# Second layer norm by row tile, four buffers for exponentials, and row scales moved by a slot

**Profiler page.** The page is one execution under the profiler, slowest core; times in us unless marked ns, Lnnn a source line. Parts: engine busy times, 40 slices in busy tenths (PEclk is TensorE's granted clock), DMA queues, the critical chain, the costliest instruction groups (busy, mean ns, idle before and its releaser), DMA issues.

```text
span 1936.8 us, 52650 instructions
## 1 busy us (share of the span) xinstructions
PE 1606.4 (83%) x16642; PEld 1318.4 (68%) x16642; DVE 1360.0 (70%) x4049; ACT 1108.6 (57%) x3281; POOL 1241.2 (64%) x1515
## 2 busy tenths in 40 slices
PE   4999999478888888888888888888888888888876
PEld 3888888466666666666666666666666666666665
DVE  5556556467777777777777777777777777777765
ACT  4555555156566656665566566656655566566654
POOL 3343343257777777777777777777777777777755
PEclk9999999789899989998999899989998999899988
DMA  5444444246665656555555565555565555565645
GB/s 180 133 139 146 137 133 135 93 91 129 127 131 125 127 124 128 125 125 125 125 128 127 124 129 125 125 125 125 127 128 124 125 125 126 124 129 126 128 84 110
DMA packets 599200, 243.96 MB, mean 126 GB/s; under 512 B 545906, under 2 KB 562290, under 8 KB 599154
## 3 DMA queue, kind: packets, MB, share of 16 engines
q1 hardware_dynamic: 599154, 243.38, 54.9%
HBM read 75.52 MB, written 33.55 MB: 56 GB/s over the span
## 4 chain that ended last, share of the span: by engine, by line
PE 48%; POOL 8%; issue 8%; ACT 7%; DVE 7%; DMA 1%; POOLq 0%; DVEq 0%; ACTq 0%; SPq 0%
PE ps_g L1172 14%; PE ps_o L1223 11%; PE ps_s L1204 6%; PE ps_g L1246 6%; PE ps_g L1190 5%; ACT prob L933 4%; PE ps_g L1159 3%; POOL prob L855 2%; DVE h L1016 2%; POOL ot L860 2%; PE ps_r L1235 2%; POOL prob L850 2%; DVE a L1047 1%; ACT k L910 1%; DVE ot_raw L1075 1%
## 5 line engine op out<-in xcount | busy, mean ns | idle before, releaser
L855 POOL TENSOR_TENSOR prob<-prob 128x512 f16<-128x512 f32 x512 | 596.6, 1168 | 209.2 <-issue 174.1
L933 ACT ACTIVATE prob<-a,least 128x256 f32<-128x256 f32 x1024 | 510.1, 502 | 262.5 <-DVE least L1047 161.7
L1047 DVE CUSTOM_DVE_ANT_0 a<-ps_s,bias 128x256 f32<-128x256 f32 x1024 | 380.2, 418 | 38.3 <-PE ps_s L1204 29.2
L1172 PE MATMUL ps_g<-h2t,attn_hi 128*128 128x256 f32 x2048 | 338.4, 288 | 11.1 <-DVE x L995 10.6
L1055 DVE TENSOR_REDUCE nonzero<-a 128x2 f32<-128x512 f32 x512 | 344.9, 679 | 0.0
L1172 PEld LDWEIGHTS ps_g<-h2t,attn_hi 128*128 128x128 f32 x2048 | 282.3, 190 | 26.2 <-DVE x L995 18.1
L1223 PE MATMUL ps_o<-pt,v 128*32 128x256 f16 x6144 | 233.3, 311 | 50.4 <-DVE ot_raw L1075 36.4
L850 POOL TENSOR_SCALAR prob<-prob 128x512 f16<-128x512 f32 x256 | 158.7, 620 | 168.6 <-ACT prob L933 142.7
L1223 PEld LDWEIGHTS ps_o<-pt,v 128*32 128x32 bf16 x6144 | 171.9, 109 | 110.4 <-issue 81.1
L1246 PE MATMUL ps_g<-attn_hi,ot 128*128 128x512 f32 x512 | 171.7, 430 | 66.1 <-POOL ot L860 61.6
L1172 PE MATMUL ps_g<-h2t,attn_lo 128*128 128x256 f32 x1024 | 205.3, 282 | 0.0
(11 more groups left out here) (110 smaller groups left out, 2760.7 us busy)
## 6 DMA issues: line engine op xcount, KB each, us to landing
x_in<-in_x SPq DMA_DIRECT2D x32, 512.0 KB, 4.3
out_t_scratch<-out_t SPq DMA_DIRECT2D x32, 512.0 KB, 3.0
h<-in_x SPq DMA_DIRECT2D x32, 512.0 KB, 5.3
out_t<-out_t_scratch SPq DMA_DIRECT2D x32, 512.0 KB, 4.3
out<-result SPq DMA_DIRECT2D x64, 256.0 KB, 2.2
adj_t_in<-in_adj_t SPq DMA_DIRECT2D x32, 256.0 KB, 3.3
adj_in<-in_adj SPq DMA_DIRECT2D x32, 256.0 KB, 5.4
pt<-prob SPq DMA_TRANSPOSE x512, 3.1
```

The lines of the kernel that those rows point to most:

```text
L855: pool.tensor_tensor(prob16[:, h % 4, 1], prob[:, h % 2], prob16[:, h % 4, 0], ALU.subtract).then_inc(p_lo_ready, 1)
L933: op = act.activation(prob[:, h % 2, t], a[:, h % AS, t], ACT.Exp, bias=least[:, h % AS, t:t + 1], scale=-1.0, accum_out=row_sum[:, u, h / ...
L1047: op = dve.tensor_tensor_reduce(a[:, h % AS, t], ps_s[:, h % QUAD, t], bias[:, u, t], -1.0, BIG, ALU.add, ALU.min, least[:, h % AS, t:t + 1])
L1172: op = pe.matmul(ps_g[:, QK_BANK[t], w * N:(w + 1) * N], (attn_hi, attn_lo)[s][:, w * KT + k, t * P:(t + 1) * P], h2t[:, m, k], start=((s, ...
```

**Timings so far.**

| what | before |
|---|---|
| time, median of 3 | 1939.9 us (1938.92 to 1941.01) |
| profiled execution: own time, span | 1938.62 us, 1936.8 us |
| busy: PE, PEld, DVE, ACT, POOL | 83%, 68%, 70%, 57%, 64% |
| mean granted TensorE clock | 0.926 |
| L933 ACT exp, 128x256: mean of one, and its accumulator read | 502 ns, 190 ns |
| L941 ACT high part of odd heads, 128x512 | 632 ns |
| L850 POOL high part of even heads, 128x512 | 620 ns |
| L855 POOL low part, 128x512 | 1168 ns |
| from the `transpose_h2` of one graph in the chain to that of the next | 1044.92 to 1094.08 us: 49.16 us |

**Computes.**

```python
h = jnp.maximum(_layernorm(x, axis=-1), 0.0)
x = x + _L0_gnn_ref(h, adj, ...)            # expert product, adjacency product, batch norm, relu
h = jnp.maximum(_layernorm(x, axis=-1), 0.0)
# attention with 16 heads of 32 features, bias = adj + adj
q, k, v = split_heads(h @ Wq.T), split_heads(h @ Wk.T), split_heads(h @ Wv.T)
a = jnp.einsum('bhnd,bhmd->bhnm', q, k) * scale + bias
row_nonzero = jnp.any(a != 0, axis=-1, keepdims=True)
p = jax.nn.softmax(jnp.where(row_nonzero, a, -jnp.inf), axis=-1)
p = jnp.where(jnp.isnan(p), 0.0, p)
x = x + jnp.einsum('bhnm,bhmd->bhnd', p, v).transpose(0, 2, 1, 3).reshape(B, N, D) @ Wo.T
```

**Patch.** The constants that place the pieces move, `y_back` and the moments are issued for one row tile at a time, two small operations go from GpSimd to VectorE, ScalarE normalises both tiles, and GpSimd's order within a slot changes.

```diff
+PROBS = 4
-AT_Y = 4 + MID
+AT_Y = (4 + EARLY, 4 + MID)
+AT_ONE = 4
-AT_NORM = (5 + LATE, 5 + LATE)
-AT_H = (7 + MID, 7 + LATE)
+AT_NORM = (4 + LATE, 5 + MID)
+AT_H = (7 + LATE, 8 + MID)
-AT_INVERSE = (6, 13)
-AT_SPREAD = (8, 15)
-AT_OT = (9, 16)
-OUT = {..., "h0": (6 + MID, 7 + MID), "h1": (7 + EARLY, 7 + MID),
+AT_INVERSE = (5, 12)
+AT_SPREAD = (7, 14)
+AT_OT = (8, 16)
+OUT = {..., "h0": (8 + EARLY, 8 + EARLY), "h1": (8 + MID, 8 + MID),
...
-    prob = sb("prob", [P, 2, NT, N])
+    prob = sb("prob", [P, PROBS, NT, N])
...
     # GpSimd, normaliser: now (i, u, t), without the two tensor_scalar
-            pool.tensor_tensor(ln_scale[:], ln_tmp[:, 0], neg_half[:], ALU.pow).then_inc(pool_step, 1)
+            pool.tensor_tensor(ln_scale[:, t:t + 1], ln_tmp[:, 0, t:t + 1], neg_half[:, t:t + 1], ALU.pow).then_inc(ln_scale_ready, 1)
...
     # GpSimd, slot
-            if s == AT_Y - MID + 1 and not last:
-                normaliser(ni, nu)
...
+            if head := head_at(i, u, s + LEAD, last):
+                split_prob(*head)
+            if s == AT_ONE and not last:
+                for t in range(NT):
+                    normaliser(ni, nu, t)
             if s == AT_BIAS and not last_pair:
                 ...
                 double_adj(i + 1, u)
             if s == AT_APPLY and not last_pair:
                 apply_bn(i + 1, u)
-            if head := head_at(i, u, s + LEAD, last):
-                split_prob(*head)
...
     # ScalarE
+            for half in range(2):
+                if s == AT_SPREAD[half] + 1:
+                    copy_scale(i, u, half)          # was after the exponentials of the slot
             pieces(i, u, s + EARLY, last)
...
-            wait_past(act, p_lo_ready, g - 1)
+            wait_past(act, p_lo_ready, g - PROBS + 1)
...
     # VectorE
+        def residual_one(i, u, t):                  # residual_one and row_moments in one, for tile t
+            ...
+            dve.scalar_tensor_tensor(out=x1[:, u, t], ...).then_inc(x1_ready, 1)
+            dve.bn_stats(partials[:, t], x1[:, u, t]).then_inc(partials_ready, 1)
+            dve.bn_aggr(moments[:, t], partials[:, t]).then_inc(moments_ready, 1)
+            dve.tensor_scalar(ln_tmp[:, 0, t:t + 1], moments[:, t, 1:2], LN_EPS, None, ALU.add)
+            dve.tensor_scalar(ln_tmp[:, 1, t:t + 1], moments[:, t, 0:1], -1.0, None, ALU.mult).then_inc(ln_tmp_ready, 1)
...
-            if s == AT_Y - MID and not last:
-                residual_one(*nxt(i, u))
+            if s == AT_ONE and not last:
+                residual_one(*nxt(i, u), 0)
             if head := head_at(i, u, s + LEAD, last):
-                for h in {0: (0, 1), 1: (2,), 2: (3,), 3: ()}[head[2] % QUAD]:
+                for h in {0: (0,), 1: (1, 2), 2: (3,), 3: ()}[head[2] % QUAD]:
                     add_bias(head[0], head[1], head[2] // QUAD * QUAD + h)
...
+            if s == AT_ONE and not last:
+                residual_one(*nxt(i, u), 1)
+            for half in range(2):
+                if s == AT_OT[half]:
+                    ot_scaled(i, u, half)           # was at the end of the slot
             pieces(i, u, s + MID, last)
...
     # TensorE
+            if s % H in AT_PV and (head := head_at(i, u, s, last)):
+                times_v(head[0], head[1], head[2] // QUAD)
             if s in AT_SPREAD:
                 spread_scales(i, u, AT_SPREAD.index(s))
-            if s % H in AT_PV and (head := head_at(i, u, s, last)):
-                times_v(head[0], head[1], head[2] // QUAD)
```

More of the change, by code:

```diff
@@ L620 @@
 AT_PV = tuple(QUAD * c + QUAD - 1 for c in range(KT))
-AT_INVERSE = (6, 13)
-AT_SPREAD = (8, 15)
-AT_OT = (9, 16)
-OUT = {"qk3": (6 + EARLY, 6 + MID), "h0": (6 + MID, 7 + MID), "h1": (7 + EARLY, 7 + MID),
+AT_INVERSE = (5, 12)
+AT_SPREAD = (7, 14)
+AT_OT = (8, 16)
+OUT = {"qk3": (6 + EARLY, 6 + MID), "h0": (8 + EARLY, 8 + EARLY), "h1": (8 + MID, 8 + MID),
        "qk0": (9 + EARLY, 9 + MID), "v0": (11 + EARLY, 11 + MID), "v1": (12 + EARLY, 12 + MID),
@@ L691, in phase_two @@
     moments_ready = sem("moments2_ready")
-    pool_step = sem("pool2_step")
+    ln_tmp_ready = sem("ln2_tmp_ready")
+    ln_scale_ready = sem("ln2_scale_ready")
     ln_ready = sem("ln2_ready")
@@ L819, in apply_bn, with normaliser @@
             op.then_inc(y_ready, 1)
-        def normaliser(i, u):
+        def normaliser(i, u, t):
             b = 2 * i + u
[L823 to L828, removed]
-            pool.tensor_tensor(ln_scale[:], ln_tmp[:, 0], neg_half[:], ALU.pow).then_inc(pool_step, 1)
-            pool.wait_ge(pool_step, 2 * b + 2)
-            pool.tensor_tensor(ln_shift[:], ln_tmp[:, 1], ln_scale[:], ALU.mult).then_inc(ln_ready, 1)
+            n = NT * b + t
+            wait_past(pool, h2_ready[t], b)
+            wait_alone(pool, ln_tmp_ready, n + 1)
+            pool.tensor_tensor(ln_scale[:, t:t + 1], ln_tmp[:, 0, t:t + 1], neg_half[:, t:t + 1], ALU.pow).then_inc(ln_scale_ready, 1)
+            pool.wait_ge(ln_scale_ready, n + 1)
+            pool.tensor_tensor(ln_shift[:, t:t + 1], ln_tmp[:, 1, t:t + 1], ln_scale[:, t:t + 1], ALU.mult).then_inc(ln_ready, 1)
         def split_v(i, u, t):
@@ L849, in split_prob @@
                 wait_alone(pool, exp_ready, g + 1)
-                pool.tensor_scalar(prob16[:, h % 4, 0], prob[:, h % 2], 1.0, 1.0, ALU.mult, ALU.mult).then_inc(p_hi_pool, 1)
+                pool.tensor_scalar(prob16[:, h % 4, 0], prob[:, h % PROBS], 1.0, 1.0, ALU.mult, ALU.mult).then_inc(p_hi_pool, 1)
                 pool.wait_ge(p_hi_pool, HH * b + h // 2 + 1)
@@ L854, in split_prob @@
                 wait_alone(pool, p_hi_act, HH * b + h // 2 + 1)
-            pool.tensor_tensor(prob16[:, h % 4, 1], prob[:, h % 2], prob16[:, h % 4, 0], ALU.subtract).then_inc(p_lo_ready, 1)
+            pool.tensor_tensor(prob16[:, h % 4, 1], prob[:, h % PROBS], prob16[:, h % 4, 0], ALU.subtract).then_inc(p_lo_ready, 1)
         def ot_low(i, u, half):
@@ L865, in _ @@
         double_adj(0, 0)
-        normaliser(0, 0)
+        for t in range(NT):
+            normaliser(0, 0, t)
         apply_bn(0, 1)
@@ L894, in _, with normalise @@
     def _(act):
-        def normalise(i, u):
+        def normalise(i, u, t):
             b = 2 * i + u
             wait_past(act, h2t_in_psum, 2 * b)
-            act.wait_ge(ln_ready, b + 1)
-            act.activation(h2[:, 0], x1[:, u, 0], ACT.Relu, bias=ln_shift[:, 0:1], scale=ln_scale[:, 0:1]
-                           ).then_inc(h2_ready[0], 1)
+            act.wait_ge(ln_ready, NT * b + t + 1)
+            act.activation(h2[:, t], x1[:, u, t], ACT.Relu, bias=ln_shift[:, t:t + 1], scale=ln_scale[:, t:t + 1]
+                           ).then_inc(h2_ready[t], 1)
         def h2t_high(i, u, half):
@@ L929, in softmax_exp @@
             g = H * (2 * i + u) + h
-            wait_past(act, p_lo_ready, g - 1)
+            wait_past(act, p_lo_ready, g - PROBS + 1)
             act.wait_ge(biased_ready, g + 1)
             for t in range(NT):
-                op = act.activation(prob[:, h % 2, t], a[:, h % AS, t], ACT.Exp, bias=least[:, h % AS, t:t + 1], scale=-1.0,
+                op = act.activation(prob[:, h % PROBS, t], a[:, h % AS, t], ACT.Exp, bias=least[:, h % AS, t:t + 1], scale=-1.0,
                                     accum_out=row_sum[:, u, h // HH, t, h % HH:h % HH + 1])
@@ L940, in prob_high @@
             act.wait_ge(exp_ready, H * b + h + 1)
-            act.activation(prob16[:, h % 4, 0], prob[:, h % 2], ACT.Copy).then_inc(p_hi_act, 1)
-        normalise(0, 0)
+            act.activation(prob16[:, h % 4, 0], prob[:, h % PROBS], ACT.Copy).then_inc(p_hi_act, 1)
+        for t in range(NT):
+            normalise(0, 0, t)
         for half in range(2):
@@ L954, in pieces @@
                     qk_high(i, u, t)
-            if at == AT_NORM[0] and not last:
-                normalise(ni, nu)
+            if at in AT_NORM and not last:
+                normalise(ni, nu, AT_NORM.index(at))
             if at == OUT["qk3"][0]:
@@ L978, in slot @@
             for half in range(2):
-                if s == AT_SPREAD[half] + 1:
-                    copy_scale(i, u, half)
                 if s == AT_OT[half]:
@@ L988, in _ @@
     def _(dve):
-        def residual_one(i, u):
+        def residual_one(i, u, t):
             b = 2 * i + u
[L992 to L1017, removed]
+            n = NT * b + t
+            if t == 0:
+                dve.wait_ge(landed[u], 32 * (i + 1))
+            dve.wait_ge(y_in_psum, n + 1)
+            dve.scalar_tensor_tensor(out=x1[:, u, t], in0=ps_g[:, t], scalar=0.0, in1=x_in[:, t],
+                                     op0=ALU.max, op1=ALU.add).then_inc(x1_ready, 1)
+            dve.wait_ge(x1_ready, n + 1)
+            dve.bn_stats(partials[:, t], x1[:, u, t]).then_inc(partials_ready, 1)
+            wait_alone(dve, partials_ready, n + 1)
+            dve.bn_aggr(moments[:, t], partials[:, t]).then_inc(moments_ready, 1)
+            wait_past(dve, ln_ready, n - 1)
```

(29 more changed lines are left out.)

**Outcome.** The edit cost 6.8% of the run time.

| | before | after |
|---|---|---|
| median | 1939.4 us | 2071.7 us (2069.28 to 2072.11) |
| ratio, 95% interval | | 1.068 (1.066 to 1.070) |
| profiled span | 1936.8 us | 2069.9 us |
| PE busy | 1606.4 us | 1683.5 us |
| mean granted TensorE clock | 0.926 | 0.878 |

The change costs 132 us, 4.3 us for each of the 31 graphs after the first. The prediction (1914 us, 1872 to 1958) missed, and on the wrong side.

A forecast was written before the change was run, and what follows sets the result against it. TensorE was taken to set phase two's pace, losing time in waits once per graph. Terms of -1.25, -0.7 and +1.1 us summed to -0.85 per graph, times 31 -26 us: 1914 us, between 1872 and 1958.

The forecast's parts named there:

- Row scales and product of O a slot earlier: TensorE's 1.25 us wait per graph before a product with V should go, gaining about 39 us.
- Late batch norm: GpSimd's new order delays the turn back by up to 1.9 us per graph, about 1.1 on average.
- Both tiles normalised 10.5 us after the turn back starts: Before the transposes: heads on ScalarE and GpSimd make both normalised tiles ready at about 10.5 us, against 9.0 before.
- Net I put a gain of 0.7 us per graph here: Around the transposes: work filling the long wait, against later tiles and a new small wait, nets 0.7 us gained per graph.
- a new wait of 1 to 2 us: On TensorE: the second pair of transposes stands close before its first user, costing 1 to 2 us.
- The sum: Per graph, -1.25 - 0.7 + 1.1 = -0.85 us; times 31 is -26 us, giving 1914 us.
- The way to the other side: Late batch norm's gap delays normalisation, more stretches at half clock: 1 us more per graph, 1970 us; slower 0.30.

**Why the prediction was wrong.**

The main cause of the loss is the new place of the transposes of the normalised rows and of the copies of their results out of PSUM: directly in front of the products for Q and K that need them. TensorE then waits 2.3 us per graph for their low parts, in two small pieces, with waits of 3.1 and 0.8 us shortly ahead of them in the graph read, and goes on at half clock (the 1.2 GHz level) through the next products. With only these places put back, the changed kernel fell from 2071.7 to 2013.0 us, half-clock time from 505 to 333 us, and the time that TensorE was busy at half clock, from 430 us on, from 357 to 203 us. That the place costs this is shown; that it is the pauses which keep the clock low is read from one graph and was not tested by itself.

The second cause is GpSimd's order: the batch norm of the next graph stands behind the splitting of a head. With only that order put back the changed kernel took 2030.1 us, 42 less, and with both put back 1954.2 us. So these two carry 117.5 us of 187. The 187 is the cost of the rest of the change, because one part is a gain: with the row scales and the product of O moved by a slot alone, the kernel before fell from 1939 to 1884.2 us. The 70 us that are left, no less than the 59 of the transposes, come with what stays changed; 51 of them are a longer wait for the normalised rows.

Step by step:

- Row scales and product of O a slot earlier, forecast at -39 us: right in sign and in the wait. Alone it measured -55 us. The wait of 36 us went, but other waits grew and TensorE's idle time fell by only 21 us; the larger part, 30 us of busy time, came with less time at half clock (287 to 211 us), which the forecast did not have. That the two sizes are near is partly luck.
- Late batch norm, forecast at 1.1 us per graph, up to 1.9: right in mechanism, a little small. The wait measured 1.45 us on average and 2.19 in the graph read, and putting the order back in the changed kernel gave 42 us (34 forecast).
- Both tiles normalised 10.5 us after the turn back starts, 9.0 before: it was 11.2 us (1043.88 to 1055.09). Right in kind. The forecast had named why: a head on ScalarE between the tiles, a head on GpSimd ahead of them. The trace shows the first tile's moments ready at 1046.67 and GpSimd starting on them at 1050.86; the turn by single tiles bought nothing.
- "Net I put a gain of 0.7 us per graph here": this is the step that failed. It set the work moved in front of the transposes, at full clock, against a new wait of 1 to 2 us (2.3 measured), and gave that wait its own length as its price. Up to the first product for Q and K that was nearly right: from the turn back to it TensorE took 15.6 us before (1035.91 to 1051.52) and 16.0 after (1043.88 to 1059.92), and 0.9 us of the 16.0 are scores (1044.46) that stood ahead of the turn back before, so 0.5 us was gained in these graphs. The loss came behind it: to the next product with V it was 7.1 us before (5.9 without the wait for `ot_raw`, which the first step counts) and 10.1 us after. Of these 4.2 us, 1.4 are the wait in the middle and 2.8 are slower matmuls, as the clock stayed at half until about 1067.3. Before, it had risen at 1050.9, ahead of the first product. Over 28 graphs the two stretches average -0.32 and +4.17, so +3.85 us per graph where -0.7 was forecast.
- The sum with the measured terms: +3.85 + 1.45 - 1.25 = 4.05 us per graph, times 31 is 126 us; 132 were measured.
- The way to the other side was named with the right kind of mechanism (more stretches at half clock), tied to the late batch norm and not to the transposes, and with 1970 us it was much too small.

One rule bears on it. The Trainium skill, "TensorE: Matmul & The Clock Gate", in "HAM oscillation — how this bites in real kernels", prices a stretch at the low clock at half its length. By that, as an estimate, the 505 - 287 = 218 us of added half-clock time would cost 109 us; PE busy rose by 77 us. The difference is the half-clock time in which TensorE only waited: in the changed kernel it was busy for only 2.64 of 4 us in part of such a stretch. Of the half-clock time from 430 us on it was busy for 201 us before and 357 after, and half of these 156 us more is 78. Where the two differ, the busy time decides.

The wait for the row scales, at 3.0 us per graph the largest in the changed kernel's list, is not a cause of its own. With the transposes put back it is gone from the list and the wait for the layer norm is 6.1 us; with ScalarE's two normalisations in a row it stays at 3.0, the wait for the layer norm goes, and the time doesn't move (2073.3 us), since the wait for K behind it grows from 0.5 to 1.7 us per graph.

What stays open: of the 70 us between 1954.2 and 1884.2 us, 51 are the longer wait for the normalised rows, from the head between the two normalisations. Taking that head away shortened the wait from 6.14 to 4.55 us but made the kernel slower (1992.9 us), partly by a later landing of transposed probabilities (+33 us), partly by 68 us more busy time at a lower clock. Of the 152 us more of work at half clock, about a third (47 us) lies behind the long wait, where the shorter wait leaves more work to the low stretch; the rest comes from the clock falling more often elsewhere in the graph (35 times instead of 6), and why it does wasn't tested. The four buffers for exponentials, the statistics by single tile and the new order of VectorE's work were never run by themselves.

**What to carry to other kernels.**

When a long wait can't be removed, what follows it counts as much as the wait: keep transposes and their evictions far enough ahead of their users that TensorE runs without pauses afterwards, and price a new small wait with the matmuls that stay at half clock behind it (here 2.3 us of waits, of which 1.4 stood behind the first product, took part in a loss of 4.2 us behind it). Try the parts of a combined change one at a time: a gain of 55 us was hidden in a loss of 132. When a wait vanishes from the list, look at what the same engine waits for just before and just behind it.

**What the runs showed of the hardware.**

- A kernel with a longer wait can be the faster one. With a wait of 6.14 us per graph the kernel took 1954.2 us and TensorE was busy 1574.4 us; with 4.55 us it took 1992.9 and was busy 1642.2 us. In the first the low clock fell largely on idle time (0 us busy of 2 at 0.50), in the second on work (5.64 us busy of 6 at 0.50). That explains about a third of the work at half clock that the second has more (47 of 152 us); the rest lies in 29 more stretches at 0.50 elsewhere.
- The Trainium skill, "TensorE: Matmul & The Clock Gate", in "Part 1: The HAM clock gate", describes the low rate as what the engine falls back to when idle and activity as what ends it. The traces agree for the fall after the waits of 4.5 to 6 us, and they add that a stretch with small waits (2.64 us busy of 4) stayed at 0.50 until unbroken work had followed it.
